# All work of a fused attention kernel in one written order, with steps for the softmax and part of the opening's rounding on GpSimd

## The diff under test

`plan_items` (shown above) and its constants go; a written text gives all items in order, with the engine that empties each. Items of one tiling mostly stand together, scores stand further ahead, and `exp`, `recip`, `moments`, `root` and `norm` become steps with places of their own; GpSimd takes its products in the order of the `recip` steps. In the opening GpSimd rounds the weights while VectorE rounds the first image; text V of the second image (`vt:1`) stays in the opening, that of the first moves far back; warm-up matmuls go from 29 to 24. The mask arrives as 16-bit words instead of being cast by ScalarE. The arithmetic stays.

```diff
-O_FIRST = 4
-
...
-BURST = 6
-WARM = {("peak",): 12, ("posg",): 4, ("tok", 1): 4, ("xnT", 0): 2, ("vt", 0): 2, ("xnT", 1): 4, ("vt", 1): 1}
+WARM = {("peak",): 12, ("posg",): 4, ("tok", 1): 4, ("xnT", 0): 2, ("vt", 1): 2}
...
-def plan_items(B, H, PAIRS, CHUNKS, HID, VH, LAG):
-
-
-
-    items = []
-    turn = [0]
-
-    def add(kind, *key, eng=None):
...
-    tail += [("f1", 1, m) for m in range(HID)] + [("f2", 3), ("f2", 0), ("f2", 4)]
-    for it in tail:
-        add(*it, eng=engines.get(it[0]))
-    return items
+ORDER = """
+    peak>V posg>A tok:1>V tok:2>V xnT:0>A
+    vt:1>A
+    xnT:1>A wa>A tok:3>V tok:4>V xnT:2>A v:1.0>V norm:3.4 v:2.1>V k:0.0>A v:1.1>V q:0.1>A q:0.2>A
+    aT:2>A aT:1>V ta>V
+    xnT:4>A v:2.0>A xnT:3>A
+    T:0.2>V T:0.0>A T:0.3>V T:0.7>A T:0.1>V T:0.10>A T:0.4>V T:0.9>A aT:0>A T:0.5>V T:0.6>A
+    v:3.1>V v:4.1>V k:0.2>A q:0.0>V
+    T:0.12>V T:0.14>A T:0.8>A T:0.13>A aT:4>A T:0.15>A T:0.17>A s:0>V s:1>V T:0.11>V aT:3>V
+    k:0.3>V exp:0 k:0.1>A exp:1 q:1.0>V
+    T:0.16>A T:1.0>V T:1.4>A T:1.1>A T:1.2>A s:2>V s:3>V T:1.5>A s:13>V s:14>V exp:2 s:9>V s:10>V recip:0 exp:3
+        T:1.10>V T:1.11>A
+    q:0.3>A k:1.1>A
+    T:1.13>V s:4>V s:5>V T:1.9>A recip:1 T:1.7>A s:6>V s:7>V T:1.17>V recip:2 exp:4 vt:0>A exp:5 T:1.12>A
+        T:1.14>V T:1.15>A T:1.16>V
+    s:8>V exp:6 s:17>V
+    T:1.8>V recip:3 exp:7 recip:4 T:1.6>V recip:5 exp:8 recip:6 exp:9 recip:7 s:11>V s:12>V T:1.3>V exp:10 s:15>V
+        s:16>V
+    q:1.2>A recip:8 v:3.0>V exp:11 exp:12 k:1.2>V recip:9 x:2>V exp:13 xt:0.0.1>A k:1.0>V exp:14 recip:10 x:1>A
+        x:8>V q:1.1>V recip:11 exp:15 k:1.3>A exp:16 recip:12 exp:17 recip:13 q:1.3>A recip:14
+    s:18>V s:19>V s:20>V s:21>V exp:18 s:22>V s:23>V
+    x:12>V xt:0.1.0>V exp:19 recip:15 recip:16 exp:20 v:4.0>V x:14>A recip:17 x:6>V x:5>A recip:18 exp:21
+        xt:0.0.0>A recip:19 x:11>V exp:22
+    s:29>V s:30>V s:24>V s:25>V exp:23
+    s:35>V s:26>V recip:20 recip:21 exp:24
+    x:0>A x:13>A recip:22 x:10>A x:7>A x:15>V x:9>V x:4>V exp:25 xt:0.1.1>A x:3>A x:17>V x:16>A
+    s:27>V s:28>V recip:23 exp:26 recip:24 recip:25 exp:27 exp:28 s:33>V s:34>V recip:26 s:31>V s:32>V o:0.0>A
+        o:0.1>A o:0.2>V exp:29 o:1.0>A o:1.1>V o:1.2>A recip:27
+    x:24>A exp:30 x:20>A recip:28 x:22>V recip:29 recip:30 exp:31 x:23>V y:1>V recip:31 exp:32 xt:1.0.0>V x:27>V
+        x:18>V exp:33 xt:1.1.0>A recip:32 exp:34 xt:1.0.1>V recip:33 recip:34 y:2>V exp:35 x:28>V x:21>V x:19>A
+        x:26>A x:30>A recip:35 x:33>V x:25>V x:29>V moments:1.2 x:31>A x:35>V xt:1.1.1>V root:1.2 norm:1.2 x:34>A
+        x:32>A
+    o:2.0>A o:2.1>A o:2.2>V
+    x2T:1>A x2T:2>A
+    o:3.0>V o:3.1>V o:3.2>A
+    f1:0.0>A
+    y:0>V
+    y:3>V y:4>V moments:3.4.0 f1:0.4>A root:3.4.0 f1:0.1>A norm:3.4.0 f1:0.5>A f1:0.2>A f1:0.3>A x2T:3>A x2T:4>A
+        x2T:0>A f2:1>V f1:1.3>A f1:1.1>A f1:1.0>A f1:1.5>A f1:1.2>A f1:1.4>A
+    f2:0>V
+    f2:4>V f2:2>V f2:3>V
+"""
+
+
+def read_order(text):
+
+
+
+    steps = []
+    for word in text.split():
+        name, _, eng = word.partition(">")
+        kind, _, digits = name.partition(":")
+        key = tuple(int(d) for d in digits.split(".")) if digits else ()
+        steps.append((kind, key, eng))
+    return steps
...
@@ -186,7 +139,10 @@
     G = B * PER
     assert NP == 2 * TP and NT == 32 and U * H == 128 and STRIP * H == 32 and SPLIT * NB <= NS and H % 4 == 0 and B == 2
 
-    items = plan_items(B, H, PAIRS, CHUNKS, HID, VH, LAG)
+    order = read_order(ORDER)
+    items = [step for step in order if step[2]]
+    at = iter(range(len(items)))
...
@@ -410,12 +366,6 @@
             return copy(v[:, b * JT + 2, 0:HDV // 4], bank[:, 0:HDV // 4])
 
 
-        ROOT_AT = sum(kind == "s" for kind, _, _ in items[:index["y", 2]]) - 2
-        NORM_AT = index["y", 2] + 4
-        while items[NORM_AT][2] != "V":
-            NORM_AT += 1
...
                                  tpos[:, (b * CHUNKS + c) % SLOTS, :]).then_inc(band_landed[b][c], 16)
             move_text_bands(sp, 1)
-            for n in (1, 2, 3, 0, 4):
+            for n in [key[0] for kind, key, _ in items if kind == "f2"]:
                 wait_emptied(sp, "f2", n)
...
@@ -476,7 +426,10 @@
                                         ALU.pow).then_inc(rstd_ready, 1)
 
             pool.wait_ge(neghalf_set, 1)
-            for nth in range(4):
+            root(0)
+            pool.wait_ge(scale_found, 2)
+            nc.gpsimd.tensor_scalar(wf, wf, scales[0:KP, 5:6], ROUND, ALU.mult, ALU.add).then_inc(w_rounded, 1)
+            for nth in (1, 2, 3):
                 root(nth)
             pool.wait_ge(ld["bout"], 16)
             for n in range(NTILES):
@@ -484,9 +437,12 @@
                 wait_normed(pool, 1, n)
                 nc.gpsimd.tensor_tensor(h[:, n, :], h[:, n, :], boutb[:], ALU.add).then_inc(bout_added, 1)
             move_text_bands(pool, 0)
-            for g in range(G):
-                if g == ROOT_AT:
-                    root(4)
+            for kind, key, _, _ in steps:
+                if kind == "root":
+                    root(root_ranges.index((min(key), max(key) + 1), 4))
+                if kind != "recip":
+                    continue
+                g = key[0]
 
                 pool.wait_ge(recip_done, g + 1)
                 e = att_tile(g)
@@ -498,7 +454,6 @@
                                             rsum[:, g:g + 1], 1.0, ALU.mult, ALU.mult).then_inc(weights_done, 1)
                     e = e[:, 0:NP]
                 nc.gpsimd.tensor_scalar(e, e, rsum[:, g:g + 1], 1.0, ALU.mult, ALU.mult).then_inc(weights_done, 1)
-            root(5)
 
         @block.scalar
         def _(act):
@@ -510,9 +465,8 @@
             nc.scalar.activation(act_dummy[:], act_dummy[:], ACT.Copy, bias=0.0)
 
 
-            for i, (kind, key, eng) in enumerate(items):
-                bank = psum[:, i % 8, :]
-                if kind == "s":
+            for kind, key, eng, i in steps:
+                if kind == "exp":
 
                     g = key[0]
                     wait_emptied(act, "s", g)
...
@@ -576,10 +531,6 @@
                     last = nc.scalar.activation(hidden[group][:, m, :], bank[:, 0:hidden[group].shape[2]], ACT.Gelu,
                                                 bias=colv[:, c:c + 1])
                 last.then_inc(emptied["A"], 1)
-                if (kind, *key) == ("xnT", NTILES - 1):
-
-                    act.wait_ge(ld["mask"], 16)
-                    nc.scalar.copy(mask[:], maskf).then_inc(mask_cast, 1)
 
         @block.vector
...
@@ -602,11 +553,15 @@
                 ins.then_inc(ln_step, 1)
                 dve.wait_ge(ln_step, ln[0])
 
-            def moments(group):
+            def gather(group):
 
                 for n in group:
                     last = nc.vector.bn_stats(stats[:, n, :], h[:, n, :])
-                ln_done(last)
+                return last
+
+            def moments(group, gathered=None):
+
+                ln_done(gathered or gather(group))
                 for n in group:
                     last = nc.vector.bn_aggr(meanvar[:, n, :], stats[:, n, :])
                 ln_done(last)
@@ -620,33 +575,35 @@
                     nc.vector.tensor_scalar(xn[:, n, :], h[:, n, :], meanvar[:, n, 0:1], rstd[:, n:n + 1],
                                             ALU.subtract, ALU.mult).then_inc(xn_ready, 1)
 
-            pieces = [(wf, w_low, w8, 1)]
-            for b in range(B):
+            def divide_round(b):
+                part = xf[:, :, b * NP:(b + 1) * NP]
+                nc.vector.tensor_scalar(part, part, scales[0:KP, 4:5], ROUND, ALU.mult, ALU.add).then_inc(x_rounded, 1)
+
+            def clip(part8, integers):
+                nc.vector.tensor_scalar(part8, integers, QMAX, -QMAX, ALU.min, ALU.max).then_inc(x_clipped, 1)
+
+            def clip_image(b):
                 cs = slice(b * NP, (b + 1) * NP)
-                pieces.append((xf[:, :, cs], x_low[:, :, cs], x8[:, :, cs], 0))
-
-            def divide_round(n):
-                part, _, _, of = pieces[n]
-                nc.vector.tensor_scalar(part, part, scales[0:KP, 4 + of:5 + of], ROUND, ALU.mult,
-                                        ALU.add).then_inc(x_rounded, 1)
-
-            def clip(n):
-                _, integers, part8, _ = pieces[n]
-                dve.wait_ge(x_rounded, n + 1)
-                nc.vector.tensor_scalar(part8, integers, QMAX, -QMAX, ALU.min, ALU.max).then_inc(x_clipped, 1)
-
-            recips = [0]
-
-            def reciprocal(g):
-                recips[0] = g + 1
-                dve.wait_ge(exp_done, g + 1)
-                nc.vector.reciprocal(rsum[:, g:g + 1], esum[:, g:g + 1]).then_inc(recip_done, 1)
+                dve.wait_ge(x_rounded, b + 1)
+                clip(x8[:, :, cs], x_low[:, :, cs])
 
             dve.wait_ge(ld["txt"], 16)
             wait_zeroed(dve, "h")
             moments((0,))
 
-            for i, (kind, key, eng) in enumerate(items):
+            landed_for = []
```

(96 more changed lines are left out.)

## The computation

```python
def fake_quant(v):
    s = jnp.maximum(jnp.max(jnp.abs(v)), 1e-08) / QMAX
    return jnp.round(jnp.clip(v / s, -QMAX, QMAX)) * s
xq = fake_quant(x)
wq = fake_quant(w)
out = jnp.einsum('bcxpyq,dcpq->bxyd', xp, wq)
...
q = q / jnp.float32(DK) ** 0.5
content_logits = jnp.einsum('bhid,bhjd->bhij', q + rel_content_bias, k)
pos = central_mask_embed(n, F)
pos_k = (pos @ Wpos).reshape(2 * n - 1, H, DK).transpose(1, 0, 2)
pos_logits = jnp.einsum('bhid,hjd->bhij', q + rel_pos_bias, pos_k)
pos_logits = relative_shift(pos_logits)
attn = jax.nn.softmax(content_logits + pos_logits, axis=-1)
out = jnp.einsum('bhij,bhjd->bhid', attn, v)
out = out.transpose(0, 2, 1, 3).reshape(b, n, H * DV)
return out @ Wout + bout
...
h = jax.nn.gelu(jnp.einsum('td,hd->th', xt, in_weight) + in_bias, approximate=False)
out = jnp.einsum('th,ho->to', h, out_weight)
...
h = _L0_tok_ref(x, L0_tok_w, L0_tok_b)
h = jnp.concatenate([h, txt], axis=1)
h = h + _L0_attn_ref(_layernorm(h, axis=-1), ...)
h = h + _L0_ffn_ref(_layernorm(h, axis=-1), ...)
```

## Baseline

| | before |
|---|---|
| time, median of 3 runs (us) | 135.6 (135.1 to 139.75) |
| time of the profiled execution (us) | 134.94 |
| its span (us) | 133.1 |
| TensorE matmuls busy (us) | 123.9 |
| VectorE busy (us) | 66.8 |
| ScalarE busy (us) | 63.8 |
| GpSimd busy (us) | 39.5 |
| TensorE on warm-up matmuls (us), 29 of them | 9.8 |
| granted TensorE clock, share of full, in each of 14 stretches | 1.00 |

### One profiled run, no edit

One profiled execution on the slowest core, in us unless ns is written; L12 is line 12 of the kernel. 1 busy time (PEld: TensorE's weight loads), 2 busy tenths in 40 slices (PEclk: granted clock), 3 DMA queues, 4 the chain that ended last, 5 costly groups with the idle time before them and its releaser, 6 DMA issues.

```text
span 133.1 us, 3418 instructions
## 1 busy us (share of the span) xinstructions
PE 123.9 (93%) x1183; PEld 79.8 (60%) x1183; DVE 66.8 (50%) x263; ACT 63.8 (48%) x204; POOL 39.5 (30%) x99
## 2 busy tenths in 40 slices
PE   6999999999998897999799889999969999999992
PEld 2354765466665653666455545776455679886881
DVE  2699319656459476486718634666530233510041
ACT  2112322784559867366916963954277210314400
POOL 6313073000029426063806841837050000300000
DMA  3999991000786968841000000000000000010011
GB/s 103 243 279 232 360 272 39 0 5 0 205 231 185 202 170 228 226 119 49 0 0 7 0 0 5 2 0 0 5 0 0 5 0 0 0 34 30 0 32 44
DMA packets 8192, 11.03 MB, mean 83 GB/s; under 512 B 1408, under 2 KB 6752, under 8 KB 8176
## 3 DMA queue, kind: packets, MB, share of 16 engines
q1 hardware_dynamic: 7552, 10.11, 28.0%
q10 hardware_dynamic: 336, 0.34, 1.2%
q0 software_dynamic: 288, 0.36, 1.1%
HBM read 5.06 MB, written 0.44 MB: 41 GB/s over the span
## 4 chain that ended last, share of the span: by engine, by line
PE 82%; DVE 5%; ACT 5%; POOL 3%; issue 3%; ACTq 0%
PE psum L857 10%; PE psum L969 9%; PE psum L996 9%; PE psum L871 9%; PE psum L794 7%; PE psum L1006 6%; PE psum L980 6%; PE psum L936 5%; PE psum L920 5%; PE psum L907 3%; DVE att L705 3%; ACT att L520 3%; PE psum L962 2%; POOL att L500 2%; PE psum L849 2%
## 5 line engine op out<-in xcount | busy, mean ns | idle before, releaser
L520 ACT ACTIVATE att<-att,nmax 128x288 f32<-128x288 f32 x36 | 18.9, 525 | 8.9 <-DVE nmax L705 8.9
L705 DVE CUSTOM_DVE_ANT_0 att<-psum,att 128x288 f32<-128x288 f32 x36 | 15.7, 446 | 5.2 <-PE psum L929 3.3
L497 POOL TENSOR_SCALAR textw<-att,rsum 128x32 f32<-128x32 f32 x32 | 9.3, 290 | 27.6 <-DVE rsum L643 27.6
L500 POOL TENSOR_SCALAR att<-att,rsum 128x256 f32<-128x256 f32 (+1 forms) x36 | 17.2, 480 | 1.0 <-DVE rsum L643 1.0
L936 PE MATMUL psum<-idf,att 128*128 128x128 f32 x72 | 13.5, 285 | 2.2 <-ACT attT L354 1.0
L936 PEld LDWEIGHTS psum<-idf,att 128*128 128x128 f32 x72 | 8.0, 141 | 9.5 <-issue 4.8
L996 PE MATMUL psum<-xnT,w_s 96*128 96x256 f32 (+1 forms) x48 | 12.5, 409 | 0.2 <-ACT xnT L529 0.2
L871 PE MATMUL psum<-wv_s,xnT 96*128 96x384 f32 (+2 forms) x32 | 12.6, 524 | 0.0
L969 PE MATMUL psum<-attT,v 128*32 128x288 f32 x192 | 12.5, 408 | 0.0
L475 POOL TENSOR_TENSOR rstd<-vareps,neghalf 128x1 f32<-128x1 f32 (+2 forms) x6 | 4.4, 726 | 26.3 <-DVE vareps L614 26.3
L794 PE MATMUL psum<-warm 128*128 128x512 bf16 x29 | 9.8, 478 | 1.2 <-DVE act_dummy L587 1.2
(11 more groups left out here) (112 smaller groups left out, 198.8 us busy)
## 6 DMA issues: line engine op xcount, KB each, us to landing
att<-tpos SPq DMA_DIRECT2D x32, 144.0 KB, 2.7
w_s<-in_w SPq DMA_DIRECT2D x2, 576.0 KB, 12.8
wv_s<-in_wv SPq DMA_DIRECT2D x1, 576.0 KB, 7.7
wo_s<-in_wout SPq DMA_DIRECT2D x1, 576.0 KB, 10.8
attT<-in_bucket_mask SPq DMA_DIRECT2D x1, 447.5 KB, 10.7
wqT_s<-in_wqT SPq DMA_DIRECT2D x1, 386.0 KB, 8.5
wq_s<-in_wq SPq DMA_DIRECT2D x1, 384.0 KB, 9.5
wk_s<-in_wk SPq DMA_DIRECT2D x1, 384.0 KB, 10.0
```

The source lines that it names most:

```text
L500: nc.gpsimd.tensor_scalar(e, e, rsum[:, g:g + 1], 1.0, ALU.mult, ALU.mult).then_inc(weights_done, 1)
L520: nc.scalar.activation(e, e, ACT.Exp, bias=nmax[:, g:g + 1], scale=-1.0, accum_out=esum[:, g:g + 1]).then_inc(exp_done, 1)
L705: last = nc.vector.tensor_tensor_reduce(e, bank[:, 0:N], e, -1.0, BIG, ALU.add, ALU.min, nmax[:, g:g + 1])
```

## On the chip

Faster: a run takes 7.3% less time than it did.

| | before | after |
|---|---|---|
| time, median (us) | 136.85 (135.1 to 139.75, 4 runs) | 125.38 (124.92 to 126.25, 4 runs) |
| ratio after to before | | 0.927 (95%: 0.917 to 0.937) |
| span of the profiled execution (us) | 133.1 | 123.1 |
| TensorE idle (span less busy, us) | 9.2 | 4.5 |
| joints of tiling, counted in the order | 54 | 41 |

The median of before has one more run than it had ahead of the prediction. By the ratio the change takes 9.9 us away, by the spans 10.0 us.

The account below looks back on a forecast made before the run. The prediction took TensorE to bound the kernel; 2.3 us from joints of tiling, 2.5 from idle time and 0.9 from the opening sum to 5.7 us, from 135.6 to about 129.9 us, range 126.8 to 134.0.

Parts of the forecast that it names:

- That TensorE bounds the kernel: Whole kernel: TensorE busy 123.9 of 133.1 us, so only fewer or cheaper matmul stretches or less idle time save time.
- Joints of tiling: TensorE's order: changes among full, 64-row and 32-column items fall from 54 to about 41, 0.18 us each, saving 2.3 us.
- the two projections that the prediction compares: Tiling cost on TensorE: a Q projection takes 0.97 us behind a transpose, 1.17 us behind text scores in 32 columns.
- The opening: Kernel start: GpSimd rounds weights beside VectorE, one text V moves out, less warming up; saves 0.9 us.
- Idle time in the middle: Between first and last matmul: scores further ahead and reciprocals placed separately remove about half of 5.6 us idle, 2.5 us.
- The way to the other side: Score bunches: six take VectorE 2.6 us, TensorE about 1.6; full banks make TensorE wait, 137.5 us; chance of slower 0.07.

## Looking back

### Why the direction was right and the gain too small

The forecast was 129.9 us, between 126.8 and 134.0, from gains of 2.3 us for fewer joints of tiling (changes among the full array, 64-row and 32-column use of it), 2.5 us of idle time and 0.9 us in the opening. The kernel after took 125.38 us, 1.4 us under the lower end, so the gain was 9.9 us and not 5.7.

The main cause of the outcome: TensorE hardly waits any more for the softmax and for copies that stood behind it on ScalarE. The kernel went from 133.1 to 123.1 us of span, and of these 10.0 us TensorE's idle time between the first and the last matmul gave 4.7 us (5.6 to 0.9). The old kernel by its own rules, but with the transposes eight instead of four score tiles behind, exponentials six items behind their scores and reciprocals not bound to later scores, took 130.6 us, 4.6 us less, with four joints of tiling more. So nearly half of the gain is earlier supply of the softmax, shown by a run on its own. Most of that is lead: with the transposes eight score tiles behind alone, the old kernel took 131.6 us, 3.8 us less.

Point by point:

- **That TensorE bounds the kernel and only its matmul and idle time count: right.** VectorE became busier (66.8 to 69.8 us) while the kernel became 10 us shorter, and TensorE is now busy for 96% of the span.
- **Joints of tiling, 13 fewer at 0.18 us, 2.3 us: right.** With 16 joints put back into the new order, and nothing waiting on them, the kernel took 127.44 instead of 125.38 us, 0.13 us a joint by the medians, 0.17 by the spans. Thirteen joints are 1.7 to 2.2 us. In the chain it is seen at single items: a pair of transposes takes 0.37 us behind scores and 0.22 behind other transposes; two scores alone take 0.69 us, and in a row of six 0.55. (Of the two projections that the prediction compares, that of 1.17 us is a Q and that of 0.97 us a K of the same shape.) The Trainium skill says in "TensorEngine Tiling (Array Packing)", section "Key Properties", that a change of tiling mode drains TensorE. The trace agrees in that the first work behind a change takes longer, by the amounts above.
- **The opening, 0.9 us: too large, and wrong in cause.** Up to the third transpose of normalised rows, and with the moved text V projection (0.65 us) counted, the new kernel is some 0.65 us ahead, an estimate: 14.52 + 0.65 = 15.17 us against 17.11 less one V projection of 1.29 us, which the new order does later, 15.82 us. With the 1.49 us that this projection took in the old opening it is 0.45 us. The rounding on GpSimd brought nothing: it takes 0.87 us there, VectorE's clips end at 9.20 instead of 9.01 us, and the scale that the first projection waits for starts at 9.12 instead of 8.93 us. Warm-up matmuls fell from 9.8 to 8.6 us, with other work in their place. That this is what helped is read from the chains, and no run isolates it.
- **Idle time in the middle, "about half of 5.6 us", 2.5 us: the step that failed.** 4.7 us went, nearly all of it. The prediction gave no row for halving, and half of 5.6 is 2.8, not 2.5. The trace of the kernel before shows waits with removable causes: reciprocals bound to the next score (2.25 us between the end of text scores and a transpose, though TensorE had other work for most of it), and copies for position terms behind four exponentials on ScalarE (1.2 and 0.9 us).
- **What the sum left out: waiting that the profile counts as busy.** The 72 weight transposes took 13.5 us before and 9.9 after. A pair of them right behind a wait takes 0.41 us, against 0.22 us behind other transposes. In the old kernel with transposes eight score tiles behind they had no idle time before them, and the group took 12.0 us: some 1.5 us were restarts behind waits. The other 2.1 us are mostly joints, part of the 13 above: counted in the order, 11 joints stood right before weight transposes in the old kernel, 12 in the one with more lead, and 3 in the new one. With 16 joints put back, 7 stood there and the group took 10.7 us, 0.2 us more for each of the four.
- **The way to the other side, bunches of six scores that fill the banks: did not come.** The chain has six scores in 1.66 us, followed at once by the outputs; in the whole of 16 to 75 us TensorE is not idle. VectorE does need 0.45 us a score. Why the banks sufficed was not tested.

By these measurements 4.7 us are idle time, some 1.5 us restarts at the transposes, 1.7 to 2.2 us joints and 1.2 us warm-up matmuls: 9.1 to 9.6 of the 10.0 us. The rest isn't assigned.

The places of the softmax steps and the lead of the scores are partly two ways to the same thing. In the old kernel reciprocals freed alone took 1.7 us off (133.5 us), lead alone 3.8 us, and both with later exponentials 4.6 us. With exponentials and reciprocals bound to the scores again in the new order only 1.35 us came back (126.73 us). A chain that loses one link waits at the next: with reciprocals freed alone TensorE's idle time in the middle fell only from 5.6 to 5.1 us, and the attention outputs waited 1.8 us instead of 1.1.

Still open: how the last 2.1 us of idle time between the old kernel with the softmax ahead (3.0 us in the middle) and the new one (0.9 us) divide among the order of the bands, that of the outputs and the opening. That wasn't tried.

### What to carry to other kernels

When TensorE is the limit, walk the chain of waits and ask of each link whether it is needed or only follows from where a step was written; if each has an avoidable cause, count nearly all the idle time as gain, not half. Try more lead of the producer first: here it alone gave 3.8 of 9.9 us. Add to it that the instruction behind a wait is longer too (0.41 against 0.22 us for a pair of transposes here), which the busy share hides. Group items by array tiling only among those with slack: a joint costs 0.13 to 0.17 us, while one band that came late cost 2.8 us.

### What the runs showed of the hardware

After a long wait of TensorE the granted clock fell, although the engine had been busy all through the 9 us before. In the profiled execution of the new kernel with 16 joints of tiling put back and some position bands late, TensorE was busy 1.25 of 4 us and then had a stretch at 0.62 of the full clock, as its mean. By stretches (start and end, length, then busy times of the engines, granted clock, DMA share, GB/s):

```profile
39.00:43.00 4.00, 1.25 (x24) 0.81 (x20) 3.60 (x10) 2.42 (x9) 1.14 (x3) 1.00 0.75 211
43.00:47.50 4.50, 4.50 (x24) 2.44 (x24) 2.61 (x13) 1.75 (x7) 3.72 (x8) 0.62 0.75 189
47.50:60.00 12.50, 12.50 (x126) 7.47 (x127) 9.11 (x41) 10.47 (x36) 6.31 (x17) 1.00 0.31 79
```

And its chain there:

```profile
43.51 2.10 PE psum L881 x8
45.61 1.88 PE psum L818 x4
...
47.85 1.17 PE psum L818 x4
```

Four scores take 2.10 us, 1.17 us in the kernel before, and a Q projection 1.88 us, while the K projection after the recovery takes 1.17 us: for a while the engine ran at the lower of its two levels, 1.2 instead of 2.4 GHz. In the stretch from 47.5 us on the granted clock is back at 1.00. This execution took 131.97 us, the others of the same kernel 129.23 to 130.44 us, so this is a sight of one execution and explains nothing of the comparison.

VectorE's clip of 96x512 numbers (int16 to bf16) took 0.70 us where GpSimd was rounding beside it for part of the time, and 0.42 us in the kernel before, where it was not. One instruction of one execution shows it, and no run isolates the cause.
